# Copying x into the result in memory and adding the feed-forward rows by scatter

## The edit

The sum with x moves into the transfers to memory. SyncE copies each chunk of x, 1024 rows of 512 numbers, to the result in memory, behind the loads of units 14, 18, 22 and 26. VectorE copies the down product to one of 6 buffers `ffn` (there were 9 buffers `rows`), and GpSimd's scatter adds it to the result's rows; the first scatter of a chunk waits for that chunk's copy. The gathers of x rows are gone.

```diff
-YS, TG, SS, HS, XR = 4, 6, 2, 4, 9
+YS, TG, SS, HS, OS = 4, 6, 2, 4, 6
+COPY_AFTER = (14, 18, 22, 26)
...
+                if g in COPY_AFTER:
+                    c = COPY_AFTER.index(g)
+                    sp.dma_start(out_rows[c * D:(c + 1) * D, :], x_rows[c * D:(c + 1) * D, :]).then_inc(x_copied[c], 16)
...
-            def gather_rows(f):
-                if f >= XR:
-                    pool.wait_ge(out_written[f % XR], 16 * (f // XR))
-                nc.gpsimd.indirect_dma_start(rows[:, f % XR, :], None, x_rows, rows_of(f)).then_inc(rows_in[f % XR], 16)
-
             def scatter(f):
-                pool.wait_ge(added, f + 1)
-                nc.gpsimd.indirect_dma_start(out_rows, rows_of(f), rows[:, f % XR, :], None).then_inc(out_written[f % XR], 16)
+                if f % FU == 0:
+                    pool.wait_ge(x_copied[f // FU], 16)
+                pool.wait_ge(ffn_copied, f + 1)
+                nc.gpsimd.indirect_dma_start(out_rows, rows_of(f), ffn[:, f % OS, :], None,
+                                             compute_op=ALU.add).then_inc(out_written[f % OS], 16)
...
-                for f in (2 * p + 3, 2 * p + 4):
-                    if 0 <= f < NF:
-                        gather_rows(f)
...
-            def add_x(f):
-                dve.wait_ge(rows_in[f % XR], 16 * (f // XR + 1))
+            def ffn_copy(f):
+                if f >= OS:
+                    dve.wait_ge(out_written[f % OS], 16 * (f // OS))
                 dve.wait_ge(down_done, f + 1)
-                nc.vector.tensor_tensor(rows[:, f % XR, :], down_bank(f), rows[:, f % XR, :], ALU.add).then_inc(added, 1)
+                nc.vector.tensor_copy(ffn[:, f % OS, :], down_bank(f)).then_inc(ffn_copied, 1)
...
-                        pe.wait_ge(added, f - PAIR - 1)
+                        pe.wait_ge(ffn_copied, f - PAIR - 1)
```

More of the change, by code:

```diff
@@ L85, in build @@
         hidden = sb("hidden", [P, HS, MT, 2, TOK], F32)
-        rows = sb("rows", [P, XR, TOK], F32)
-        ones = rows[:, 0, :]
+        ffn = sb("ffn", [P, OS, TOK], F32)
+        ones = ffn[:, 0, :]
         up_raw = hidden[:, 0, :, :, :].rearrange("p m h t -> p (m h t)").rearrange("p (f m) -> p f m", f=FU)
@@ L108, in build @@
         t_in = [sem(f"t_in{i}") for i in range(TG)]
-        rows_in = [sem(f"rows_in{i}") for i in range(XR)]
-        out_written = [sem(f"out_written{i}") for i in range(XR)]
+        x_copied = [sem(f"x_copied{c}") for c in range(CH)]
+        out_written = [sem(f"out_written{i}") for i in range(OS)]
         ones_set = sem("ones_set")
@@ L131, in build @@
         down_done = sem("down_done")
-        added = sem("added")
+        ffn_copied = sem("ffn_copied")
         block = ctx.enter_context(nc.Block(no_gpsimd_drain=True))
@@ L249, in _ @@
                         scatter(f)
-                for f in (2 * p + 3, 2 * p + 4):
-                    if 0 <= f < NF:
-                        gather_rows(f)
-            for s in range(XR):
-                pool.wait_ge(out_written[s], 16 * ((NF - 1 - s) // XR + 1))
+            for s in range(OS):
+                pool.wait_ge(out_written[s], 16 * ((NF - 1 - s) // OS + 1))
         @block.scalar
@@ L415, in _ @@
                     for f in down_of(j - 1):
-                        add_x(f)
+                        ffn_copy(f)
                 if j < L_GROUPS:
```

## The computation

```python
def cond(x, adapter_ids, weight):          # weight (16, 1024, 1024)
    w = weight[adapter_ids]                # one matrix for each of the 8 batch entries
    return jnp.einsum('bsi,boi->bso', x, w)

def ffn(x, up, down, perm):                # 16 heads, up (16, 64, 256), down (16, 256, 64)
    t = x.reshape(b * l, Dm)[:, perm].reshape(b * l, h, d)
    t = jnp.einsum('bhd,hdm->bhm', t, up)
    t = jax.nn.gelu(t, approximate=False)
    t = jnp.einsum('bhm,hmd->bhd', t, down)
    return t.reshape(b * l, h * d)[:, jnp.argsort(perm)].reshape(b, l, Dm)

return x + ffn(cond(x, ids, weight), up, down, perm)
```

## Baseline

| what | before |
|---|---|
| three runs | 316.03, 321.85, 324.42 us |
| the profiled execution | 320.63 us, span 318.8 us, granted clock 0.989 |
| TensorE (PE) busy | 301.2 us, 94% of the span |
| ScalarE (ACT), VectorE (DVE), GpSimd (POOL) busy | 178.9, 138.2, 119.1 us |
| DMA | 77.94 MB, mean 244 GB/s |
| q1 (SyncE), q0 (GpSimd's indirect transfers), q10 (ScalarE) | 37.3%, 23.0%, 8.0% of 16 engines |

### Profiler output for the unedited kernel

One profiled execution on the slowest core, in us unless ns is written; L12 is line 12 of the kernel. 1 busy time (PEld: TensorE's weight loads), 2 busy tenths in 40 slices (PEclk: granted clock), 3 DMA queues, 4 the chain that ended last, 5 costly groups with the idle time before them and its releaser, 6 DMA issues. The chain is left out here.

```text
span 318.8 us, 5297 instructions
## 1 busy us (share of the span) xinstructions
PE 301.2 (94%) x2184; PEld 241.6 (76%) x2184; DVE 138.2 (43%) x144; ACT 178.9 (56%) x210; POOL 119.1 (37%) x104
## 2 busy tenths in 40 slices
PE   8699999999999999999999999999999999776994
PEld 4599999999989879596987969497796955233441
DVE  3546527448625562371527444072625133213332
ACT  5447347368549653957367473666457077437650
POOL 2000000058840047280706207372623237763534
PEclk9989999999999999999999999999999999979999
DMA  6999999889995849679693948865251425653513
GB/s 203 364 418 367 367 364 351 331 281 336 406 414 208 327 161 331 251 265 342 228 315 103 346 152 296 299 231 166 75 176 53 127 77 170 200 184 99 195 68 132
DMA packets 23495, 77.94 MB, mean 244 GB/s; under 512 B 2864, under 2 KB 11312, under 8 KB 18480
## 3 DMA queue, kind: packets, MB, share of 16 engines
q1 hardware_dynamic: 6768, 43.65, 37.3%
q0 software_dynamic: 7712, 25.18, 23.0%
q10 hardware_dynamic: 8992, 8.78, 8.0%
HBM read 60.82 MB, written 16.78 MB: 243 GB/s over the span
## 5 line engine op out<-in xcount | busy, mean ns | idle before, releaser
L476 PE MATMUL ps<-x_hi,w_hi 128*128 128x256 f32 x496 | 141.7, 286 | 0.7 <-issue 0.7
L477 PE MATMUL ps<-x_lo,w_hi 128*128 128x256 f32 x496 | 140.7, 284 | 0.0
L478 PE MATMUL ps<-x_hi,w_lo 128*128 128x256 f32 x496 | 140.6, 283 | 0.0
L476 PEld LDWEIGHTS ps<-x_hi,w_hi 128*128 128x128 f32 x496 | 94.8, 191 | 7.6 <-issue 7.6
L368 DVE TENSOR_TENSOR w_lo<-w_raw,w_hi 128x1024 fp32r<-128x1024 f32 x62 | 73.2, 1221 | 60.5 <-ACT w_hi L269 39.3
L477 PEld LDWEIGHTS ps<-x_lo,w_hi 128*128 128x128 f32 x496 | 94.9, 191 | 0.0
L478 PEld LDWEIGHTS ps<-x_hi,w_lo 128*128 128x128 f32 x496 | 94.8, 191 | 0.0
L231 POOL DMA_INDIRECT t_raw<-y_rows,idx x32 | 37.0, 1155 | 116.7 <-DMA y_rows<-y_out 108.1
L313 ACT ACTIVATE hidden<-ps 128x1024 f32<-128x1024 f32 x64 | 61.5, 1028 | 24.4 <-PE ps L511 14.5
L269 ACT ACTIVATE w_hi<-w_raw 128x1024 fp32r<-128x1024 f32 x62 | 62.5, 1059 | 11.2 <-ACT y_out L290 9.5
L290 ACT ACTIVATE y_out<-ps 128x512 f32<-128x512 f32 x31 | 18.6, 598 | 86.6 <-PE ps L478 85.8
(11 more groups left out here) (29 smaller groups left out, 104.0 us busy)
## 6 DMA issues: line engine op xcount, KB each, us to landing
w_raw<-w SPq DMA_DIRECT2D x30, 1024.0 KB
y_rows<-y_out ACTq DMA_DIRECT2D x32, 256.0 KB
x_raw<-x_cols SPq DMA_DIRECT2D x7, 1024.0 KB
w_raw<-w SPq DMA_DIRECT2D x2, 512.0 KB, 8.7
hidden<-up SPq DMA_DIRECT2D x1, 1024.0 KB, 9.2
down_sb<-down SPq DMA_DIRECT2D x1, 1024.0 KB, 10.1
w_raw<-w SPq DMA_DIRECT2D x2, 256.0 KB, 3.5
t_raw<-y_rows,idx POOLq DMA_INDIRECT x32
```

The costliest lines, as they stand in the source:

```text
L476: nc.tensor.matmul(acc, w_hi[:, ws, k, col], x_hi[:, xs, k, :], start=(k == 0), stop=False)
L477: nc.tensor.matmul(acc, w_hi[:, ws, k, col], x_lo[:, xs, k, :], start=False, stop=False)
L478: last = nc.tensor.matmul(acc, w_lo[:, ws, k, col], x_hi[:, xs, k, :], start=False, stop=(k == KT - 1))
```

## Forecast, written ahead of the run

The prediction took TensorE to bound the kernel almost everywhere. It summed 321.85 + 1 (copies) + 1 (last scatter) - 3 (idle time) to about 321 us, and predicted 320.5 us, range 313 to 329 us.

## Timing with the edit

Run time went down by 2.4%.

With the change the kernel takes 310.95 us (median of 10 runs, 309.95 to 312.48), before 322.01 us (10 runs, 316.03 to 324.72). The kernel before varies much more than the changed one, so the ratio is taken from its undisturbed runs: 0.9757, 95% interval 0.9709 to 0.9806, that is 2.4% faster. The interval reaches from 1.9 to 2.9%: the kernel is faster, but that it is so by over 2% is not certain. In three later series the kernel before had medians of 318.72, 321.70 and 319.61 us.

What follows compares the result with a forecast made beforehand.

Steps and rivals of the forecast that it cites:

- copies + 1: In SyncE's queue between weight loads: four 2.1 MB copies of x stall the loads 0 to 2 us in all, entered as +1.
- last scatter + 1: At the run's end: the last scatter becomes a read, add and write, adding 1 us to the 3.4 us after its issue.
- idle time - 3 us: Between 270 and 300 us: GpSimd's shorter queue may return about 3 us of TensorE's 7 us of idle time.
- The gathers are off the path: On GpSimd: removing the 32 gathers of x and their issue time gains nothing directly, as TensorE bounds almost everywhere.
- Faster by over 2% if the 7 us are all due to the gathers or to GpSimd's queue, near 314 us: Between 270 and 300 us: all 7 us of TensorE's idle time go, time near 314 us; faster by over 2%, chance 0.24.
- the upper of the two estimates: Each copy of x in SyncE's queue: 13 us if reading and writing count apart, against 6.4 us if bytes count once.

## Looking back

### Why the prediction was wrong about the gathers and right about the copies

The forecast was 320.5 us, range 313 to 329 us, most likely within 2% of the time before; the measured median is 310.95 us, and the ratio of 0.9757 would put a kernel of 321.85 us at 314.0 us. That this lies in the range is owed to the range's low end and not to the working: of the sum's terms, copies + 1, last scatter + 1, idle time - 3 us, the profiles have about 0, + 3.0 and - 9.6.

The main cause: taking the gathers of x off GpSimd removes 9.6 us from the last stage, in which there are no units of the first product left. From VectorE's 17th to its 32nd read of a down product it took 52.5 us before and 42.95 us after. With x brought into the kernel before by plain transfers of SyncE instead (in unpermuted order, so the sums are of other rows), the kernel took 308.0 us; with only the last nine of the 32 gathers left on GpSimd, 319.3 us. In the changed kernel with plain scatters, which leave x out of the result, it took 308.7 us, and 318.3 us with the gathers put back for nobody to read.

- **The gathers are off the path.** This is the step that failed. It was argued from GpSimd's busy time (less than 20 of 30 us in each stretch that was read) and from TensorE being busy in the middle of the run, and carried over to the last stage. Busy time doesn't show it: from 270 to 300 us GpSimd is busy for 19.15 us before and 19.27 us after. What differs is its time for a pair of blocks, the 0.30 us between two transfers included: before, six transfers (two each of gathers of t, scatters and gathers of x), one every 1.3 us, took 7.97 us (264.90 to 272.87 us of a second profile of the kernel before), after, the four that are left 6.4 us, while TensorE needs 6.57 us. There the signals of TensorE's products came up to 7.8 us after the recorded matmuls, in the first profile 7.9 us.
- **GpSimd's shorter queue may return 3 of TensorE's 7 idle us.** The place was right, the size not: all 7.1 us of idle time between 270 and 300 us went, and the lower clock that followed the idling (0.94 granted in that stretch, 1.00 after). The last stage became 9.6 us shorter.
- **Faster by over 2% if the 7 us are all due to the gathers or to GpSimd's queue, near 314 us.** This rival's condition is what happened, but its time was too low by the prediction's own terms: 321.85 + 1 + 1 - 7 is 316.9 us, 1.6% faster; 314 us takes the 3 us of the sum off once more. That the time came out near 314 us is luck: the stage gave back 9.6 us, and the last scatter took 3.0. The idle stretch had a sign that the profile showed: ScalarE's and VectorE's waits in it were not put down to any recorded instruction.
- **The copies stall the weight loads by 0 to 2 us.** Right: with and without the four copies, x left out of the sum in both, the kernel took 308.7 and 308.8 us. A copy took 13.2 us, the upper of the two estimates, and ScalarE's split waited 0.7 us longer for loads in all.
- **The adding scatter costs 1 us at the end.** Right in kind, too small: from VectorE's last read to the end of the span it went from 4.4 to 7.4 us. With plain scatters in the changed kernel it was 4.1 us.

What stays open is how GpSimd's quick transfers delay TensorE, and whether the products themselves or only their signals are late: the ends of matmuls are modelled. It isn't the bytes (plain transfers of as many, 157 GB/s from 270 to 300 us as against 159 GB/s in the second profile of the kernel before, cost nothing), nor a wait for the rows (with plain scatters and rows that nobody waits for, the loss was there: 318.3 us). It isn't a slow load of instructions either: the one at 268 to 272 us took 0.93 to 0.95 us in the four profiles with late signals, and 0.95 to 1.8 us in the others. With adding scatters between the gathers, the gathers put back into the changed kernel cost as much, 318.1 us, but by another way: GpSimd needs 9.2 to 9.6 us for a pair against 6.57 us, a gather of t comes 3.0 us late, and the last scatters pile up; TensorE's signals come at most 0.7 us late there. Whether moving the last nine gathers is enough by itself is open too: one execution took 308.9 us with no loss in the last stage, three took 313.9 to 316.3 us, and without the first 23 the kernel was no faster (319.3 us). The Trainium skill says that descriptors of such transfers are written to rings in SBUF (DMA: Bandwidth & Descriptors, Terms); no run here shows whether that has to do with it.

### What to carry to other kernels

Compare GpSimd's issue time for one step of the loop, the pauses between transfers included, with the step of the bounding engine stage by stage, the last stage first: a busy share of 37% hid a stage with 7.97 us of issuing for every 6.57 us of TensorE's work. Idle time of the bounding engine whose releaser the profile can't name is a question to settle before a forecast, not a share to guess at. A read that GpSimd does only to feed a sum can go into the transfer to memory, at the price of a longer last transfer, or to a queue of another engine where the addresses allow it.

### What was not expected of the hardware

Transfers issued by GpSimd every 1.3 us went with signals of TensorE's products up to 7.9 and 7.8 us after the recorded matmuls in the two profiles of the kernel before, and 7.0 us with the last nine gathers alone; the delay began, and reached 5.2 us, while the full clock was granted, and the length of the last stage repeated to 0.01 us. The last adding scatter of 128 rows of 2 KB took 1.55 us to issue and 6.0 us from issue to the end of the run, a plain one 0.97 and 3.4 us; 32 of them raised GpSimd's queue from 5,152 to 7,200 packets for the same 16.79 MB. Copies of 2.1 MB from memory to memory took 12.3 to 13.6 us beside weight loads, and the kernel was no slower for them (308.7 against 308.8 us).
